# The kept sum and the skip term of a scan group enter PSUM behind unit 13 in place of ahead of unit 0

**Trace summary.** The page is one execution under the profiler, slowest core; times in us unless marked ns, Lnnn a source line. Parts: engine busy times, 40 slices in busy tenths (PEclk is TensorE's granted clock), DMA queues, the critical chain, the costliest instruction groups (busy, mean ns, idle before and its releaser), DMA issues. The chain is left out here.

```text
span 4945.6 us, 76098 instructions
## 1 busy us (share of the span) xinstructions
PE 4136.9 (84%) x28688; PEld 3630.6 (73%) x28688; DVE 3631.8 (73%) x3292; ACT 2813.1 (57%) x4362; POOL 3039.2 (61%) x1453
## 2 busy tenths in 40 slices
PE   8878988988888888988988988677999973499994
PEld 4368777787777787777777777566888852499993
DVE  5679999999999999999999999732333343365663
ACT  5566567567667657657657756444444431365652
POOL 0069999999999999999999999500000002433335
PEclk9989999999999999999999999887999985799996
DMA  2466766666766757766756766623000041454543
GB/s 111 175 205 224 231 230 223 220 223 231 236 214 234 232 201 226 254 204 220 240 202 229 244 205 214 206 100 137 9 5 8 9 108 37 160 193 180 189 181 109
DMA packets 298968, 872.81 MB, mean 176 GB/s; under 512 B 29866, under 2 KB 116786, under 8 KB 289698
## 3 DMA queue, kind: packets, MB, share of 16 engines
q1 hardware_dynamic: 280994, 764.53, 46.3%
q0 software_dynamic: 17664, 104.12, 5.9%
HBM read 778.35 MB, written 90.18 MB: 176 GB/s over the span
## 5 line engine op out<-in xcount | busy, mean ns | idle before, releaser
L918 POOL TENSOR_TENSOR sc_hc<-sc_hst,sc_crow 128x1024 f32<-128x1024 f32 x640 | 1507.6, 2364 | 210.9 <-DVE sc_hst L966 180.3
L966 DVE TENSOR_TENSOR_SCAN sc_hst<-sc_da,sc_ring 128x1024 f32<-128x1024 f32 x640 | 1442.6, 2275 | 159.6 <-ACT sc_ring L838 103.5
L698 PE MATMUL sc_ring<-sc_table,sc_ut 128*128 128x128 f32 x10240 | 1293.8, 281 | 76.8 <-DVE sc_hst L966 40.1
L698 PEld LDWEIGHTS sc_ring<-sc_table,sc_ut 128*128 128x128 f32 x10240 | 1233.4, 197 | 99.7 <-issue 51.8
L728 PE MATMUL sc_yps<-keep_identity,sc_hc 128*128 128x128 f32 x8192 | 1038.5, 276 | 315.2 <-POOL sc_hc L918 315.2
L728 PEld LDWEIGHTS sc_yps<-keep_identity,sc_hc 128*128 128x128 f32 x8192 | 918.0, 142 | 396.7 <-POOL sc_hc L918 363.2
L911 POOL TENSOR_TENSOR sc_dbx<-sc_dtx,sc_brow 128x1024 f32<-128x1024 f32 x384 | 910.4, 2371 | 261.1 <-DVE sc_dtx L947 261.1
L838 ACT ACTIVATE sc_da<-sc_dt,sc_nega 128x1024 f32<-128x1024 f32 x640 | 728.2, 1142 | 308.6 <-DVE sc_hst L966 303.3
L966 DVE TENSOR_TENSOR_SCAN sc_ring<-sc_ring,sc_dbx 128x1024 f32<-128x1024 f32 x384 | 872.7, 2273 | 4.3 <-ACT sc_ring L838 3.6
L838 ACT ACTIVATE sc_ring<-sc_dt,sc_nega 128x1024 f32<-128x1024 f32 x384 | 427.9, 1114 | 613.7 <-DVE sc_hst L966 333.3
L974 DVE TENSOR_TENSOR sc_hc<-sc_ring,sc_crow 128x1024 f32<-128x1024 f32 x384 | 470.4, 1225 | 17.3 <-DVE sc_ring L966 4.3
(11 more groups left out here) (216 smaller groups left out, 5028.4 us busy)
## 6 DMA issues: line engine op xcount, KB each, us to landing
sc_crow<-scratch_rows SPq DMA_DIRECT2D x1024, 512.0 KB, 4.8
sc_brow<-scratch_rows SPq DMA_DIRECT2D x96, 512.0 KB, 6.1
sc_src<-scratch_xc SPq DMA_DIRECT2D x64, 512.0 KB, 5.7
scratch_sorted<-so_zero SPq DMA_DIRECT2D x40, 256.0 KB, 5.8
mo_xr<-scratch_sorted SPq DMA_DIRECT2D x40, 256.0 KB, 8.5
scratch_y<-mo_yo SPq DMA_DIRECT2D x40, 256.0 KB, 8.3
scratch_sz<-fr_sz SPq DMA_DIRECT2D x4, 2048.0 KB, 6.6
scratch_xc<-fr_xco SPq DMA_DIRECT2D x4, 2048.0 KB, 7.5
```

Source lines behind the costliest of these rows:

```text
L698: mm = pe.matmul(out[:, t * P:(t + 1) * P], ut[:, g % 2, t, :], table[:, r, t, :], start=True, stop=True)
L918: pool.tensor_tensor(hc[:, U % HCS, :], hst[:, grank(U) % HS, :], crow[:, U % CRING, :], ALU.mult).then_inc(s_hg, 1)
L966: dve.tensor_tensor_scan(ordered(out), ordered(decay), ordered(inputs), 0.0, ALU.mult, ALU.add).then_inc(s_h, 1)
```

**Starting point.**

| | before |
|---|---|
| time, median of 3 | 4933.15 us |
| the profiled execution: its own time | 4947.38 us |
| the profiled execution: its span | 4945.6 us |
| PE (TensorE matmul) busy | 4136.9 us, 84% |
| DVE (VectorE) busy | 3631.8 us, 73% |
| POOL (GpSimd) busy | 3039.2 us, 61% |
| ACT (ScalarE) busy | 2813.1 us, 57% |
| scan stage, 284 to 3177 us: DVE / POOL / PE busy | 2717.6 / 2676.2 / 2500.7 us of 2893 |

**Task.**

```python
# xs: the image in 4 orders k (two orders, each also reversed)
dt = softplus(einsum('bkrl,kdr->bkdl', dts, w_dt) + b_dt)
def step(h, inp):                      # over the 1024 tokens
    da = exp(dt_l[..., None] * A)      # 16 states n for each channel
    h = da * h + (dt_l * x_l)[..., None] * B_l
    y = einsum('bkdn,bkn->bkd', h, C_l)
ys = ys + Ds[None, :, :, None] * xs    # the skip term
y = ys[:, 0] + untr(ys[:, 1]) + flip(ys[:, 2]) + untr(flip(ys[:, 3]))
```

**Modification.** The matmuls that put the kept sum (`earlier_sum`) or the skip term (`skip_term`) into `yps` no longer stand ahead of the `nsum` of unit 0. TensorE now issues them in its step 14 of the group, behind the `nsum` of unit 13. The first `nsum` starts the accumulation. As the source tile is now read up to that point, its slot is refilled later: SyncE issues the load at step 4 in place of step 0, and waits for the `nsum` of unit 14 of the group before in place of that of unit 0.

```diff
+    SUM_AT = NST - 2
...
-                if n == 0 and g >= 1 and g + SRC - 1 < NG:
+                if n == 4 and g >= 1 and g + SRC - 1 < NG:
                     sp.wait_ge(s_dtx, g)
-                    sp.wait_ge(s_ns, NST * (g - 1) + 1)
+                    sp.wait_ge(s_ns, NST * (g - 1) + SUM_AT + 1)
...
             def skip_term(g):
-                              start=(t % 4 == 0), stop=False, skip_group_check=True)
+                              start=False, stop=False, skip_group_check=True)
...
             def earlier_sum(g):
-                    pe.matmul(yps[:, tokens, :], ident[:], sums(g % DB)[:, tokens], start=True, stop=False,
+                    pe.matmul(yps[:, tokens, :], ident[:], sums(g % DB)[:, tokens], start=False, stop=False,
...
             def nsum(U):
                 g, n = unit(U)
-                _, k, _ = info(g)
-                if n == 0:
-                    if g > 0:
-                        drained(pe, g - 1)
-                    if k == 0:
-                        skip_term(g)
-                    else:
-                        earlier_sum(g)
+                if n == 0 and g > 0:
+                    drained(pe, g - 1)
                 wait_hc(pe, U)
                 for t in range(TB):
                     mm = pe.matmul(yps[:, t, :], hc[:, U % HCS, t * P:(t + 1) * P], ident[:],
-                                   start=False, stop=(n == NST - 1),
+                                   start=(n == 0 and t % 4 == 0), stop=(n == NST - 1),
...
                 if 1 <= U <= NU and is_v(U - 1):
                     nsum(U - 1)
+                if 0 <= U < NU and n == SUM_AT:
+                    if info(g)[1] == 0:
+                        skip_term(g)
+                    else:
+                        earlier_sum(g)
```

**Outcome.** Change in run time: +2.5%.

The changed kernel takes 5056.49 us (median; 5051.04 to 5057.22) against 4934.53 us (4931.28 to 4942.5) for the kernel before: the ratio is 1.0249, with a 95% interval of 1.0235 to 1.0263. It is 122 us slower, where 67 us were forecast; the time lies above the stated range.

What follows compares the result with a forecast made beforehand. A ring over GpSimd, TensorE and VectorE was taken to bound each group at 45.9 us against about 44.7 before. With 1.2 us on some 56 groups, 4933 + 67 = 5000 us, range 4950 to 5030.

Steps and rivals of the forecast that it cites:

- The ring: Chain of waits per group: GpSimd 30.3 us, TensorE 7.5 us, VectorE 7.9 us, handing over 0.2 us, together 45.9 us.
- 7.5 us on TensorE to the inputs of unit 1 (5.6 before, plus 1.9): TensorE's work from unit 12's product to the next group's unit 1 inputs: 5.6 us, plus 1.9 for the sum.
- The cost of the place alone: A group, about 44.7 us before, takes 1.2 us more in some 56 ordinary groups of 64, adding 67 us.
- The early gap on VectorE: The gap ahead of scan 4 is split; unit 1's inputs come 1.9 us later, 1.2 us too late for scan 1.
- The way to the other side: Unit 1's inputs have slack in most groups; 94.7 us of gaps mostly vanish: about 4855 us; faster by over 0.2%: 0.12.

**Why the prediction was right in its direction and too small in its size.**

The changed kernel is 122 us slower because 1.8 us of TensorE work (the kept sum or the skip term) moved into a ring, a chain of waits over three engines that comes back to its start one group later and so sets the length of a group, and because in 39 of 63 groups TensorE's clock stood at half, 1.2 GHz, inside that same ring. With the low clock kept out of the ring the place alone costs 72 us; the low clock brings the other 50.

**The ring was forecast rightly.** The claim was that GpSimd works without a break from the product of unit 3 to that of unit 12, that TensorE then needs 7.5 us to the inputs of the next group's unit 1, and VectorE 7.9 us to the end of scan 3: 45.9 us a group. In the changed kernel GpSimd's part is 30.3 us and VectorE's 7.9 us. In the groups with TensorE at 2.4 GHz in its part the length is 45.8 us. When matmuls of zeros filled the idle time in which the clock used to fall, the mean over 63 groups was 45.83 us.

**That the sum's place is the cause is shown from three sides.** One step later, behind the inputs of unit 1 and with all the rest of the change kept, the kernel took 4929.3 us against 4928.92 for the kernel before. One step earlier, in TensorE's idle time ahead of unit 12's product, it took 4890.73 us. With 1.8 us of zeros more in the same place the groups at 2.4 GHz grew from 45.8 to 47.6 us. Moving only the source loads gave 4926.75 us, so they have no part in it.

**The step that failed is the term "7.5 us on TensorE to the inputs of unit 1 (5.6 before, plus 1.9)".** It priced TensorE's work by rows at 2.4 GHz. In 39 of 63 groups of the changed kernel that stretch takes 8.6 to 10.2 us, most often 9.0; over all 63 its mean is 8.4 us. In these groups TensorE stands idle ahead of it, for 2.1 to 2.9 us in all but four and for 1.3 to 1.7 us in those, and then runs at 1.2 GHz: an `nsum` takes 1.93 us in place of 1.04, the inputs of unit 0 2.81 us in place of 1.95. Such groups last 47.0 to 48.7 us, 47.5 on the mean, in place of 45.8. The granted clock of the middle of the scan stage fell from 0.99 to 0.95. Filling that idle time with matmuls of zeros brought it back to 0.98, left one group of 63 with 1.2 GHz in the ring, and brought the changed kernel from 5056.49 to 4992.93 us, 64 us, though TensorE had more to do. The same zeros in the kernel before brought 16 us, so it had paid part of this already; the difference, about 47 us, is what the change added by the clock (72 and 47 make 119; the rest to 122 us is the difference between two medians of the kernel before, 4934.53 and 4937.09 us). The Trainium skill states, in "TensorE: Matmul & The Clock Gate", section "What's actually happening", that a gate sets the array to 1.2 or 2.4 GHz by how busy it has been; the trace agrees, with nearly doubled matmul times behind the idle stretch and the full clock a few microseconds later.

**The cost of the place alone came out close, 67 us for 72, partly by luck.** The forecast had 1.2 us in 56 groups. Measured with zeros in the idle time of both kernels, it is 45.83 - 44.75 = 1.08 us in all 63, or 68 us: too much for a group and too few groups offset each other. The 44.7 us taken for a group of the kernel before fits these 44.75 us; as it stood, with its own low clock, its mean was 45.15 us.

**The early gap on VectorE was bigger than forecast.** The forecast split the gap ahead of scan 4 in two, with 1.2 us of it ahead of scan 1. On the mean of 63 groups the idle time ahead of scan 4 went from 1.67 to 0.32 us, and ahead of scan 1 from 0.14 to 2.05 us; with the zeros in the idle time it is still 1.76 us ahead of scan 1. Why it is more than 1.2 us stays open. The sum does not hang on it, as the ring's length gave the same 1.2 us (45.9 - 44.7).

**The way to the other side** was that the inputs of unit 1 have slack in most groups, so that the idle time ahead of unit 4 simply vanishes and the kernel takes 4855 us. That idle time did shrink, from 94.7 to 11.6 us, but scan 1 had no such slack: VectorE's waits for TensorE's inputs grew from 25.5 to 104.4 us. Something of it is real where the sum stands one step earlier: there the time is 4890.73 us.

**What to carry to other kernels.**

Before work is moved within an engine that others wait for, find the wait that its busy run starts from and each deadline behind it. Moved from ahead of the second deadline to ahead of the first, it brings the second no sooner and makes the first late; moved ahead of the wait, into idle time, it costs nothing. Here three neighbouring values of one constant (13, 14, 15) give 4891, 5056 and 4929 us. And where TensorE's work behind a short stop lies in such a ring, its cost should be forecast at both clocks, as the ring pays the difference one for one. The mean granted clock is not enough to judge by: with the zeros in the idle time and with the zeros ahead of the sum it is 0.98 both times, but 1 group of 63 had 1.2 GHz in the ring in the first case, and 18 in the second.

**What the runs showed of the hardware.**

TensorE's clock can fall behind a short stop, and it need not do so each time. In the changed kernel it fell behind a stop of 2.14 us (0.57 on the mean of the next 4 us), and in three groups behind one of only 1.3 us, while two groups with a stop of 2.9 us at the same place kept 2.4 GHz. In the kernel before, a stop of 2.35 us at the same step was followed by the full clock, as the busy time by stretch shows (the stop ends at 1539.15):

```profile
1536.00:1540.00 4.00, 1.65 (x16) 1.41 (x15) 3.30 (x2) 4.00 (x10) 3.10 (x2) 1.00 0.95 327
1540.00:1544.00 4.00, 4.00 (x39) 4.00 (x38) 3.97 (x4) 2.90 (x8) 3.80 (x2) 1.00 0.90 308
```

So the length of the stop alone does not decide; what does was not settled. Useless matmuls in such a stop can pay: 1.95 us of zeros in each group made the kernel before faster by 0.3% (0.9959 to 0.9979) and the changed one by 64 us.
